# Graph attention in a four-layer GNN kernel: the target's logit as one product with the narrow weights at rest, and four one-hot tiles by one instruction

## What was changed

- The target's four columns are no longer added into each edge tile's PSUM. One product with `w_ad` (128x4) at rest and the 512 turned target rows moving gives 4x512 in PSUM, in the place of the turned target rows; ScalarE copies it to SBUF, and SyncE stores it to DRAM (`ad_d`), 8 KB each step. `gat_weights` loads it back with edges along the free axis, adds it there and takes the leaky ReLU after it.
- The bias product is gone: the bias is made once as a 128x132 tile, and VectorE adds it while it evacuates the source's product; ScalarE evacuates that no more.
- VectorE's and ScalarE's orders run one step deeper. turn(s) now waits for the copy of the 4x512 of step s - 2 as well.
- The ids of `gat_weights` are loaded, and their masks made, in `gat_rows` at step 2.
- In `gat_sums` one tensor_tensor makes four one-hot tiles where four tensor_scalar did.
- All `stepper` calls share one semaphore and one count.

```diff
 # gat_rows, tensor
             def turn(s):
                 pe.wait_ge(S["gat_normed"], s + 1)
                 if s >= 2:
                     pe.wait_ge(S["gat_hT"], s - 1)
+                    pe.wait_ge(S["gat_ad"], s - 1)
...
             def product(s):
-                for j in range(GROUP):
-                    o = pX[s % 2][j // 2][:, j % 2, :]
-                    pe.matmul(o, tile(hT[:, s % 2, :], j), K["w_cat"][:], start=True, stop=False, skip_group_check=True)
-                    pe.matmul(o, K["one3"][:], K["xt_bias"][:], start=False, stop=False, skip_group_check=True)
-                    ins = pe.matmul(o[:, D:XT_W], tile(hT[:, s % 2, :], GROUP + j), K["w_ad"][:], start=False, stop=True,
-                                    skip_group_check=True)
+                pe.matmul(pT[s % 2][1][0:HEADS, :], K["w_ad"][:], hT[:, s % 2, W:2 * W], start=True, stop=True)
+                for j in range(GROUP):
+                    ins = pe.matmul(pX[s % 2][j // 2][:, j % 2, :], tile(hT[:, s % 2, :], j), K["w_cat"][:], start=True, stop=True)
                 ins.then_inc(S["gat_product"], 1)
 # gat_rows, scalar
-            def keep(s):
+            def target_part(s):
                 act.wait_ge(S["gat_product"], s + 1)
-                for m in range(2):
-                    i = s * GROUP + 2 * m
-                    ins = act.activation(G[:, i:i + 2, :], pX[s % 2][m][:], ACT.Identity)
-                ins.then_inc(S["gat_kept"], 1)
-
-            for s in range(STEPS + 2):
+                if s >= 2:
+                    act.wait_ge(S["ad_out"], 16 * (s - 1))
+                act.activation(ad[:, s % 2, :], pT[s % 2][1][0:HEADS, :], ACT.Identity).then_inc(S["gat_ad"], 1)
+
+            for s in range(STEPS + 3):
+                if 0 <= s - 1 < STEPS:
+                    normed(s - 1)
+                if 0 <= s - 2 < STEPS:
+                    turned(s - 2)
+                if 0 <= s - 3 < STEPS:
+                    target_part(s - 3)
                 if s < STEPS:
                     deviation(s)
-                    normed(s)
-                if 0 <= s - 1 < STEPS:
-                    turned(s - 1)
-                if 0 <= s - 2 < STEPS:
-                    keep(s - 2)
 # gat_rows, vector
-            for s in range(STEPS):
-                stats(s)
-                scale(s)
+            def keep(s):
+                v.wait_ge(S["gat_product"], s + 1)
+                for m in range(2):
+                    i = s * GROUP + 2 * m
+                    ins = v.tensor_tensor(G[:, i:i + 2, :], pX[s % 2][m][:], bias[:].unsqueeze(1).to_broadcast([P, 2, XT_W]), ALU.add)
+                ins.then_inc(S["gat_kept"], 1)
...
+            for s in range(STEPS + 3):
+                if 0 <= s - 1 < STEPS:
+                    scale(s - 1)
+                if s < STEPS:
+                    stats(s)
+                if s == 2:
...             # ids to floats, masks, flags: 8 operations, from gat_weights
+                if 0 <= s - 3 < STEPS:
+                    keep(s - 3)
 # gat_rows, sync: the ids' three loads first, then for s in range(STEPS + RING + 2)
+            def store_ad(s):
+                sp.wait_ge(S["gat_ad"], s + 1)
+                if s:
+                    sp.wait_ge(S["ad_out"], 16 * s)
+                sp.dma_start(K["ad_d"][:, s * W:(s + 1) * W], ad[:, s % 2, :]).then_inc(S["ad_out"], 16)
...             # load(s), then store_ad(s - RING - 2); at the end:
+            sp.wait_ge(S["ad_out"], 16 * STEPS)
 # gat_weights
+            sp.dma_start(ad[:], K["ad_d"].rearrange("h (q l) -> q h l", q=N)).then_inc(S["gw_ad"], 16)
...
-                ins = v.scalar_tensor_tensor(al[:, h, :, :], both[:, h, :, :], 0.2, both[:, h, :, :], ALU.mult, ALU.max)
+                ins = v.tensor_copy(al[:, h, :, :], both[:, h, :, :])
             ins.then_inc(S["gw_alpha"], 1)
             v.wait_ge(S["gw_alpha_turned"], 1)
+            v.wait_ge(S["gw_ad"], 16)
             for n in range(2):
-                step(v.tensor_copy(A_[:, 2 * n:2 * n + 2, :], pA[n][:]))
+                step(v.tensor_tensor(A_[:, 2 * n:2 * n + 2, :], pA[n][:], ad[:, 2 * n:2 * n + 2, :], ALU.add))
+            step(v.scalar_tensor_tensor(A_[:], A_[:], 0.2, A_[:], ALU.mult, ALU.max))
 # gat_sums, vector
-                for j in range(GROUP):
-                    i = s * GROUP + j
-                    ins = v.tensor_scalar(tile(oh[:, b, :], j), K["iota"][:], K["seg"][:, i:i + 1], None, ALU.is_equal)
-                ins.then_inc(S["hot"], 1)
+                v.tensor_tensor(oh[:, b, :].rearrange("p (j n) -> p j n", j=GROUP),
+                                K["iota"][:].unsqueeze(1).to_broadcast([P, GROUP, P]),
+                                K["seg"][:, s * GROUP:(s + 1) * GROUP].unsqueeze(2).to_broadcast([P, GROUP, P]), ALU.is_equal
+                                ).then_inc(S["hot"], 1)
```

More of the change, by code:

```diff
@@ L133, in first_edges @@
         Z = K["sums"]
-        vec = [0]
         block = st.enter_context(nc.Block())
@@ L179, in _ @@
         def _(v):
-            step = stepper(v, S["setup_vector"], vec)
+            step = stepper(v, S["vector_step"], K["steps"])
             v.memset(K["eps"][:], EPS)
@@ L916, in _ @@
             if how == "totals":
-                step = stepper(v, S["e1_vector"], [0])
+                step = stepper(v, S["vector_step"], K["steps"])
                 v.wait_ge(S["e1_edge_sum"], STEPS)
@@ L1011, in gat_matrices @@
     S, G = K["sem"], K["gat_in"]
-    step = stepper(v, S["gat_vector"], [0])
+    step = stepper(v, S["vector_step"], K["steps"])
     v.wait_ge(S["gat_loaded"], 16 * K["gat_loads"])
@@ L1150, in result @@
                 v.scalar_tensor_tensor(o, t, 0.0, o, ALU.max, ALU.add).then_inc(S["node_xo"], 1)
-            step = stepper(v, S["gin_vector"], [0])
+            step = stepper(v, S["vector_step"], K["steps"])
             v.tensor_copy(v3[:], K["v_col"][:].to_broadcast([P, SPLIT])).then_inc(S["gin_v3"], 1)
@@ L1241, in gat_rows @@
         pX = [[c.ps(f"gat_pX{b}{m}", [P, 2, XT_W]) for m in range(2)] for b in range(2)]
+        bias = c.sb("gat_bias_rows", [P, XT_W]); ad = c.sb("gat_ad", [HEADS, 2, W])
         G = K["sums"][:].rearrange("p (i w) -> p i w", w=XT_W)
+        N, L = HALF, 2 * P
+        ids = c.sb("gw_ids", [N, 3, L], I32); idf = c.sb("gw_idf", [N, 3, L])
+        same, nxt, end, pen, flags = (K[m] for m in ("gw_same", "gw_next", "gw_end", "gw_pen", "gw_flags"))
         block = st.enter_context(nc.Block())
@@ L1257, in _, with load @@
         def _(sp):
-            for s in range(KEPT, STEPS):
+            for n, name in enumerate(("prv_r", "dst_r", "nxt_r")):
+                sp.dma_start(ids[:, n, :], A[name]).then_inc(S["gw_loaded"], 16)
+            def load(s):
                 k = s % RING
@@ L1262, in _ @@
                 sp.dma_start(gd[:, k, :], K["x2_dst"][s * P:(s + 1) * P, :]).then_inc(S["dst_in"][k], 16)
+            def store_ad(s):
[3 more added lines that the diff above has]
+                sp.dma_start(K["ad_d"][:, s * W:(s + 1) * W], ad[:, s % 2, :]).then_inc(S["ad_out"], 16)
+            for s in range(STEPS + RING + 2):
+                if KEPT <= s < STEPS:
+                    load(s)
+                if s - RING - 2 >= 0:
+                    store_ad(s - RING - 2)
+            sp.wait_ge(S["ad_out"], 16 * STEPS)
         def edge_rows(s, j):
@@ L1292, in scale @@
                 v.scalar_tensor_tensor(nm[:, b, :], mv[:, b, :, 0], -1.0, rs[:, b, :], ALU.mult, ALU.mult).then_inc(S["gat_nm"], 1)
-            for s in range(STEPS):
-                stats(s)
-                scale(s)
+            def keep(s):
[4 more added lines that the diff above has]
+                ins.then_inc(S["gat_kept"], 1)
+            v.wait_ge(S["gat_bias"], 1)
+            v.tensor_copy(bias[:], pX[0][0][:, 0, :]).then_inc(S["gat_bias_set"], 1)
+            v.wait_ge(S["gat_bias_set"], 1)
+            step = stepper(v, S["vector_step"], K["steps"])
+            for s in range(STEPS + 3):
[4 more added lines that the diff above has]
+                if s == 2:
+                    v.wait_ge(S["gw_loaded"], 48)
+                    step(v.tensor_copy(idf[:], ids[:]))
+                    v.tensor_tensor(same[:], idf[:, 0, :], idf[:, 1, :], ALU.is_equal)
+                    step(v.tensor_tensor(nxt[:], idf[:, 2, :], idf[:, 1, :], ALU.is_equal))
+                    v.tensor_scalar(end[:], nxt[:], -1.0, 1.0, ALU.mult, ALU.add)
+                    v.tensor_scalar(pen[:], same[:], -1.0, FAR, ALU.add, ALU.mult)
+                    v.tensor_reduce(flags[:, 1:2], nxt[:], AX_X, ALU.min)
+                    step(v.tensor_reduce(flags[:, 0:1], same[:], AX_X, ALU.min))
+                    step(v.tensor_scalar(flags[:, 2:3], flags[:, 0:1], -1.0, FAR, ALU.add, ALU.mult))
+                if 0 <= s - 3 < STEPS:
+                    keep(s - 3)
         @block.scalar
@@ L1354, in product @@
                     pe.wait_ge(S["gat_kept"], s - 1)
```

(49 more changed lines are left out.)

## What the kernel has to compute

```python
W = einsum('b,boi->oi', coeffs_t, lin_weight)          # 128 x 128; bias, a_src, a_dst alike
xt = (x @ W.T + bias).reshape(n, H, C)                  # H = 4 heads of C = 32
alpha_src = sum(xt * a_src, -1); alpha_dst = sum(xt * a_dst, -1)
row, col = edge_index                                   # source, target of each edge
alpha = leaky_relu(alpha_src[row] + alpha_dst[col], 0.2)
ex = exp(alpha - segment_max(alpha, col)[col])
alpha = ex / (segment_sum(ex, col)[col] + 1e-16)
out = segment_sum(xt[row] * alpha[..., None], col)
```

## Where the time went without the edit

| | before |
|---|---|
| time, median of 3 | 3410.12 us |
| the profiled execution | 3416.57 us, its span 3413.8 us |
| `gat_rows`, first gather to last evacuation | 1662.7 to 2027.8 us |
| `gat_weights`, to the first row of `gat_sums` | 2028 to 2098.4 us |
| `gat_sums` | 2098.4 to 2229 us |
| ids' load begins in `gat_weights`, first logit read there | 2028.11, 2034.53 us |
| ScalarE evacuates gat_pT 128x512 (L1322), one | 575 ns |
| ScalarE evacuates gat_pX 128x264 (L1329), one | 387 ns |
| one tile of logits with the leaky ReLU (L1431) 128x196 | 504 ns |

### Profiler output for the unedited kernel

How to read it: one execution, slowest core, us unless ns; L and a number is a source line. 1 busy time by engine, 2 the same in 40 slices (tenths; PEclk the granted TensorE clock), 3 DMA queues, 4 the chain that set the end, 5 groups by cost and what they waited for, 6 DMA issues and landing times. The chain is left out here.

```text
span 3413.8 us, 66348 instructions
## 1 busy us (share of the span) xinstructions
PE 2809.6 (82%) x17104; PEld 2235.2 (65%) x17104; DVE 2245.2 (66%) x8035; ACT 1853.0 (54%) x4076; POOL 2250.8 (66%) x3038
## 2 busy tenths in 40 slices
PE   5887999999995777997399973665557789899999
PEld 4664666666664776776278762555457789877799
DVE  7776777787775444886233338889966656566565
ACT  9994666676664554443377741278853336533233
POOL 6774898898986774777765511444457755577655
PEclk8998999999997998999555555699989999999999
DMA  3222444444444777999212210078877879899899
GB/s 72 59 59 67 143 154 153 153 151 155 150 140 143 254 242 243 370 395 354 74 52 73 74 28 0 1 260 296 314 242 248 254 255 330 294 361 352 306 323 326
DMA packets 408312, 676.12 MB, mean 198 GB/s; under 512 B 61797, under 2 KB 116018, under 8 KB 407938
## 3 DMA queue, kind: packets, MB, share of 16 engines
q1 hardware_dynamic: 367586, 585.83, 49.8%
q0 software_dynamic: 40352, 86.06, 9.0%
HBM read 380.04 MB, written 265.91 MB: 189 GB/s over the span
## 5 line engine op out<-in xcount | busy, mean ns | idle before, releaser
L859 POOL DMA_INDIRECT e_rows<-h,src_row x392 | 402.2, 1026 | 119.3 <-issue 115.6
L1643 POOL COPY s_win<-sums 128x128 f32 x784 | 197.4, 295 | 174.6 <-PE s_pW L1747 151.1
L937 ACT ACTIVATE e_side_T<-e_pT 128x512 f32<-128x512 f32 x196 | 106.7, 595 | 364.7 <-PE e_pT L986 360.1
L892 DVE TENSOR_TENSOR sums<-sums,e_pS 128x128 f32 x588 | 169.7, 289 | 194.5 <-PE e_pS L978 121.0
L978 PE MATMUL e_pS<-e_hot,e_rows 128*128 128x128 f32 x1176 | 176.9, 297 | 132.0 <-DMA e_rows<-h,src_row 101.5
L1252 POOL DMA_INDIRECT gat_rows_in<-x,src_row x196 | 195.3, 996 | 130.3 <-ACT gat_h L1313 72.9
L978 PEld LDWEIGHTS e_pS<-e_hot,e_rows 128*128 128x128 f32 x1176 | 153.1, 204 | 153.9 <-DMA e_rows<-h,src_row 116.3
L174 POOL DMA_INDIRECT e_rows<-in_x,src_row x196 | 200.5, 1023 | 71.7 <-issue 59.1
L859 POOL DMA_INDIRECT e_rows<-g,src_row x196 | 196.2, 1001 | 59.7 <-issue 56.6
L1702 ACT ACTIVATE s_zr<-s_pW 128x512 f32<-128x512 f32 x196 | 117.1, 597 | 201.2 <-PE s_pW L1747 201.2
L1643 POOL COPY gn_win<-sums 128x128 f32 x392 | 123.0, 354 | 150.5 <-PE gn_pW L1745 142.4
(11 more groups left out here) (325 smaller groups left out, 8618.6 us busy)
## 6 DMA issues: line engine op xcount, KB each, us to landing
e_side_rows<-h SPq DMA_DIRECT2D x196, 256.0 KB, 4.5
gru_x<-in_x SPq DMA_DIRECT2D x98, 256.0 KB
gru_win<-sums SPq DMA_DIRECT2D x392, 64.0 KB, 1.8
x<-gru_x SPq DMA_DIRECT2D x98, 256.0 KB
h<-gru_h SPq DMA_DIRECT2D x98, 256.0 KB, 2.0
q<-e_side_out SPq DMA_DIRECT2D x98, 256.0 KB
gin_x<-x SPq DMA_DIRECT2D x98, 256.0 KB
gin_q<-q SPq DMA_DIRECT2D x98, 256.0 KB
```

The source lines that it names most:

```text
L859: pool.indirect_dma_start(g[:, k * GROUP + j, :], None, table, bass.IndirectOffsetOnAxis(K["src_row"][:, i:i + 1], 0), bounds_check=NODES_ ...
L892: v.tensor_tensor(z, z, tile(pS[s % 2], j), ALU.add).then_inc(S["added"], 1)
L1643: ins = pool.tensor_copy(tile(win[:, q % 2, :], j), Z[:, bass.ds(at[j], P)])
```

## Expected

The prediction took TensorE at the lower clock to bound the edge stage. Gains of 55 us there, 17 us in the sums and 3 us between them made 3410 - 75 = 3335 us, range 3305 to 3370 us.

## Measured

Faster: a run takes 2.5% less time than it did.

The changed kernel takes 3329.17 us (median of 4 runs, 3312.62 to 3336.62) against 3411.03 before: a ratio of 0.9745, 95% interval 0.9701 to 0.9788, or 82 us faster. Forecast were 3335 us, between 3305 and 3370.

A forecast was written before the change was run, and what follows sets the result against it.

The forecast's parts named there:

- TensorE at the lower clock sets the pace: Edge stage: TensorE busy 90.00 of 90 us, 7.15 us a step before; about 6.45 after at the lower clock.
- the terms as they were written, 1.9, 1.8 and 1.8: Edge stage, TensorE's step at the lower clock: eight transposes 1.9 us, four 128-column products 1.8, the 512-column product 1.8.
- The clock would be up for part of the stage: Edge stage: full clock part of the time, so 6.0 us a step taken, 55 us gained over 48 steps.
- full-clock floor of 5.6: Edge stage at full clock: ScalarE 5.0 us a step plus half a us for VectorE's scale, about 5.6 us.
- The reason for the clock, that four-column products were gone: Edge stage: without four-column products TensorE streams densely, so the clock rises for part of the stage; no separate size.
- the target's logit as one product with `w_ad` at rest: Edge stage: one product over 512 columns, 1.8 us at the lower clock, replaces the narrow target products.
- The one-hots, 17 us: Sums stage: one broadcast instruction for four one-hot tiles saves VectorE 0.5 us a step, 0.35 kept: 17 us.
- the price of 0.68 us for the broadcast instruction: Sums stage: the broadcast one-hot instruction was priced at 0.68 us, against 1.17 us for four one-hot tiles.
- Between the stages, 3 us: Edge stage to sums: 6.4 us of ids and masks leave, last store 2.5 and ReLU 1 us come: 3 gained.
- The way to lose, the new ring serialising each step at 7.6 us: Edge stage: copy, then store, serialises steps, 22 us lost; 3430 us with DMA waits; slower by over 0.5%: 0.03.

## Looking back

### Why the prediction was right in its total and wrong in two terms

Forecast were 75 us, and 82 came. Part of that closeness is luck, as the terms miss both ways. By the two traces, whose spans differ by 88 us, the edge stage gained 22 us more than forecast, the way to the sums 3 more, and the sums 10 less.

**The main cause.** In the edge stage TensorE was the limit: it ran without a pause (170.00 of 170 us) at the lower of its two clocks, 7.1 us a step, with 5.2 us of gathers and about 5.4 us of ScalarE's work and waits under it. The change took work off TensorE and, with that, brought the granted clock from 0.50 to 0.86, so the stage fell nearly to ScalarE's floor of 5.3: 5.48 us a step on average, 77 of the 88 us by which the two spans differ. That the clock by itself can do this is shown by the kernel before with its four-column products widened by zero columns: TensorE did more, the clock rose to 0.95, and the kernel took 3327.9 us, as the change did. The Trainium skill says, in "TensorE: Matmul & The Clock Gate", § What's actually happening, that the gate goes by how busy the array has been. The trace agrees only if busy is not read from the records of matmuls: those were 170.00 of 170 at 0.50, and 121.91 at 0.86.

**TensorE at the lower clock sets the pace, and the new wait of turn (the transposes) for the copy of the 4x512 stands bare on it: right.** Foreseen were 6.45 us a step at that clock; the one step of the changed kernel that ran almost wholly at that clock (mean 0.55) took 6.56. The terms fit less well than the total. The four products of the sources took 2.13 us and not 1.8, a price from the sums, where the clock was 0.64 and not 0.50; the copy and the last product left 0.77 us bare and not 1.0. And the terms as they were written, 1.9, 1.8 and 1.8, make 5.5 and not 5.6, and 6.5 with the 1.0.

**The clock would be up for part of the stage: right in kind, too small.** The sum took 6.0 us a step, between 6.45 and a full-clock floor of 5.6. The measured floor was 5.28. ScalarE's old share gives that too: 63.7 of 90 us is 5.06 a step, less two evacuations of 0.387, with the copy of 0.575 and the wait of 0.47 for VectorE's scale 5.3 us, so the 5.6 was added up too high. And the clock was up most of the time, with a mean of 0.86, so the step came to 5.36 us after the first three and to 5.48 with them: 77 us gained where 55 were forecast. Of the 77 about 25 (48 x (7.08 - 6.56)) are there at the lower clock too, an estimate that rests on one step; the rest is the clock.

**The reason for the clock, that four-column products were gone: half right.** With them put back into the changed kernel the clock was 0.67, not 0.50; with only the bias products taken from the kernel before it was 0.69. With the narrow products gone and the bias products put back it was 0.87. Either kind of product gone, or the narrow one widened, frees the clock, for part of the time at least. In the kernel before it took both together to hold it at 0.50; both together in the new order of the engines were not run. Why such products hold the clock down no run shows.

**Which part of the change is worth it.** The prediction counted the target's logit as one product with `w_ad` at rest as a gain. Beside the rest of the change, it costs: with the four-column products put back, and the product with `w_ad` at rest, its copy, its store and its load gone, the kernel took 3311.3 us, 18 less than the change as it stands. The edge stage was 11 us shorter there (252.0 against 262.9), as the transposes no longer waited for a copy and ScalarE had 0.57 us less in each step, and the way to the sums 2 us (67.6 against 69.3); the rest of the 18 lies within what executions differ by. What pays is the bias taken off TensorE, 2.1 us a step at 1.2 GHz beside the narrow products (with the bias products alone taken from the kernel before, steps that ran wholly at 1.2 GHz took 5.09 us and not 7.15; that is no more than the gathers' 5.2, so there the clock matters little), and the deeper order of the two other engines: the bias alone moved to VectorE in the old order gave 3365.4 us and 5.95 us a step, ScalarE waiting 1 us a step for statistics behind the new evacuation; the deeper order took it to 5.25. With the bias put back into the changed kernel it took 3360.5 us.

**The one-hots, 17 us: wrong, 6.5 between the two kernels' traces, and about 8 by the mean of seven traces.** The failed step is the price of 0.68 us for the broadcast instruction, taken from a stage where GpSimd does no arithmetic. Here GpSimd weights rows at the same time, and the instruction took 979 ns on average, and 1.46 us in a case where the two met. So the saving is 57.4 - 47.9 = 9.5 us of VectorE's time and not 0.5 us a step. With four instructions put back for the one the whole kernel took 3330.9 us against 3329.2, which can't tell 8 us from none. The Trainium skill, "Advanced Engine Details and Errata", § GPSIMD Details, says that GpSimd shares a read and a write interface with VectorE and conflicts with its instructions that have two SBUF inputs (or run in a 2-port perf mode). The trace agrees: the one-hot instruction, with two SBUF inputs, took 0.68 us apart from GpSimd's work and up to 1.58 beside it, while the sums' additions, which have one input in PSUM, keep to 1.53 to 1.55 us for four beside the same GpSimd work.

**Between the stages, 3 us: right in kind, 5.8 measured (75.1 to 69.3 us), of which 1.7 belong to the one-hots.** Those 1.7 us come because the first product of the sums waits for one one-hot instruction (1.8 us from its start to the product) and not for four (3.5). The ids and masks, 6.4 us, went away as forecast, though not for nothing: their 2.7 us on VectorE hold ScalarE 2.75 us in the edge stage's second step. What came on can be read from the changed kernel's timeline:

```profile
1944.48 0.59 ACT L1373 ACTIVATE gat_ad<-gat_pT 4x512 f32<-4x512 f32 x1 [1.46 <-PE gat_pX L1402]
1944.48 0.77 DVE L1317 TENSOR_TENSOR sums<-gat_pX,gat_bias_rows 128x264 f32<-128x264 f32 x2 [1.28 <-PE gat_pX L1402]
1946.87 0.32 SPq L1434 DMA_DIRECT2D gw_ad<-ad_d  x1
...
1946.91 1.07 DVE L1464 COPY gw_alpha<-sums 128x196 f32<-128x196 f32 x4 [1.66 <-PEq L1234]
...
1950.43 1.42 DVE L1469 TENSOR_TENSOR gw_a<-gw_pA,gw_ad 98x512 f32<-98x512 f32 x2 [2.45 <-DMA gw_ad<-ad_d]
1951.88 1.23 DVE L1470 SCALAR_TENSOR_TENSOR gw_a<-gw_a 98x1024 f32<-98x1024 f32 x1
```

The last copy starts at 1944.48, and the load of the target's part at 1946.87: 2.4 us, of which 1.4 are bare, as VectorE's last evacuation runs beside it to 1945.25 and 0.27 us went by before the next stage in the kernel before as well. The prediction had 2.5 for this and nothing for the load back: the addition waits for it until 1950.43, 0.7 us longer than for the turned logits (1948.04 + 1.67). The leaky ReLU took 1.23 us, and copying the logits (1.07 us for four) instead of the leaky ReLU on them (1.77) gave back 0.7.

**The way to lose, the new ring serialising each step at 7.6 us: it didn't come.** After the second step, which the masks made 9.0 us long, and the third of 6.56, the step stayed at 5.28 to 5.5 us, and from 1690 to 1935 us no engine waited for SyncE's stores.

### What to carry to other kernels

An engine that shows busy all the time can still be slowed by its own mix: here products of four columns and of three rows kept TensorE at 1.2 GHz with 100% busy, and padding with zero columns was worth 90 us. Ask of every change to such a stage what it does to the clock, and then which floor lies under it, engine by engine, with the round trips between them. Price an instruction from a stretch where its neighbours run too, and price a small product by the distance between its neighbours' starts, not by its own record.

### What the runs showed of the hardware

- More columns, less time: 4 to 132 columns in four products a step took the granted clock from 0.50 to 0.95 and the step from 7.08 to 5.40 us.
- A bf16 product of three rows between fp32 products has a record of 0.29 us and costs 0.52 us at 1.2 GHz (1.39 against 0.87 us a tile; 7.15 against 5.09 us for a step with four of them and without).
- A tensor_tensor of 128x512 with both inputs in SBUF takes 0.68 us, and 1.46 us beside a GpSimd tensor_tensor of 1.05 us. A tensor_scalar of 128x128 takes 0.28 us, and up to 1.12 us in the same stage.
